# An fp32 transformer block on one core: the MLP in two phases through a DRAM buffer, with fc2 as seven Strassen products

### What does this kernel compute?

```python
def rmsnorm(x, g, d):
    n = jnp.linalg.norm(x, axis=-1, keepdims=True)
    return x / jnp.maximum(n, EPS) * d ** 0.5 * g
def modulate(x, scale, shift):
    return x * (1.0 + scale[:, None, :]) + shift[:, None, :]
mod = jax.nn.silu(c) @ ada_w.T + ada_b
shift_msa, scale_msa, gate_msa, shift_mlp, scale_mlp, gate_mlp = jnp.split(mod, 6, axis=-1)
gate_msa = jnp.tanh(gate_msa)
gate_mlp = jnp.tanh(gate_mlp)
h = modulate(rmsnorm(x, g1, D), scale_msa, shift_msa)
...
o = o @ proj_w.T + proj_b
x = x + gate_msa[:, None, :] * o
h2 = modulate(rmsnorm(x, g2, D), scale_mlp, shift_mlp)
m = jax.nn.gelu(h2 @ fc1_w.T + fc1_b, approximate=True) @ fc2_w.T + fc2_b
x = x + gate_mlp[:, None, :] * m
```

### What was edited?

The MLP stage is cut into two phases. In the first, fc1 runs over all entries in nine blocks (two of two entries, seven of four), so that a matmul has 256 or 512 moving columns. One step takes two hidden tiles, m and m + 9; the low pass of the 64 features left over (576 = 4 x 128 + 64) is a matmul on 64 rows for each tile, one on the upper and one on the lower half of the rows. ScalarE applies the GELU to both tiles, VectorE makes the four Strassen sums of the activations (four further operations), and the seven left operands, 128 x 896 values for a pair of entries, go to a DRAM buffer. In the second phase, for each pair of entries and each of nine steps, these 448 KB are read back, ScalarE makes the high part, VectorE the low part, and TensorE runs 7 products of 3 passes with 288 moving columns, into seven banks. After the ninth step one ScalarE copy and seven VectorE operations combine the products, and gate, bias and residual follow. The weights arrive in another layout from the host, fc2's Strassen sums are made on VectorE, and fc2's weights are loaded later, in the course of the first phase. Most tiles of the second phase lie in the memory of tiles of the first. Core of the diff:

```diff
-EARLY_TILES = 2
+MP = MT // 2
+EARLY = 2
...
+    g_d = nc.dram_tensor("gelu_sums", [PAIRS, MP, P, 7 * T], F32, kind="Internal").ap()
...
+def load_w1_pair(sp, pair, n, fc1_w, fc1_tail, landed):
+    _, _, _, raw, x_raw = pair
+    sp.dma_start(raw[:, :, :, :].rearrange("p a k n -> p (a k n)"), fc1_w[n]).then_inc(landed, 16)
+    for i in range(2):
+        sp.dma_start(x_raw[i * TAIL:(i + 1) * TAIL, :, :].rearrange("p a n -> p (a n)"), fc1_tail[n]
                      ).then_inc(landed, 16)
...
+    BLOCKS = [(0, 2), (2, 2)] + [(b, 4) for b in range(4, B, 4)]
+    LAST = len(BLOCKS) - 1
+    STEPS = len(BLOCKS) * MP
+    MADE = B - 2
+    ALL = 2 * STEPS
...
-        act_hi = sb("act_hi", [P, 2, 2 * T], F32R)
-        act_lo = sb("act_lo", [P, 2, 2 * T], F32R)
-        z_ps = ps("z_ps", [P, 2, 2, BANK])
-        f_ps = ps("f_ps", [P, 2, BANK])
+        g = [at(f"g_{i}", [P, 2, 7, T], F32, g_at + i * G_BYTES) for i in range(2)]
+        acc = ctx.enter_context(nc.psum_tensor("acc", [P, 8, BANK], F32))
+        PRODUCTS = ((0, 6), (5, 7), (4, 4), (1, 5), (2, 2), (6, 3), (3, 0))
+        P1, P6, P5, P7, P2, P3, P4 = (acc[:, bank, 0:NH] for _, bank in PRODUCTS)
+        a_f = [at(f"a_f_{i}", [P, 7, T], F32, o) for i, o in enumerate((x_at, x_at + C_BYTES, tail_at))]
+        a_hi = [at(f"a_hi_{i}", [P, 7, T], F32R, o)
+                for i, o in enumerate((h0_at[0], h_at[1] + W2_BYTES, h_at[0] + C_BYTES))]
+        a_lo = [at(f"a_lo_{i}", [P, 7, T], F32R, o) for i, o in enumerate((h0_at[1], h_at[0], h_at[0] + 2 * C_BYTES))]
...
+        def x_plan(blk):
+            if blk == LAST:
+                return []
+            first, count = BLOCKS[blk + 1]
+            places = ((1, 3, 4), (4, 6, 7)) if blk == 0 else tuple((2 * i, 2 * i + 1, 2 * i + 2) for i in range(count))
+            return [(first + i,) + places[i] for i in range(count)]
+        W2_EARLY = {(3, 2): 0, (4, 2): 1, (5, 2): 2, (LAST, 0): 3, (LAST, 2): 4, (LAST, 4): 5, (LAST, 6): 6}
...
         @block.sync
         def _(sp):
+            def load_a(p, k):
+                sp.dma_start(a_f[k % 3][:, :, :].rearrange("p a b -> p (a b)"),
+                             g_d[bass.ds(p, 1), k, :, :].rearrange("a p s -> (a p) s")).then_inc(a_in[k % 3], 16)
...
+                    sp.wait_ge(s_step, 4 * q + 4)
+                    pairs = count // 2
+                    sp.dma_start(g_d[first // 2:first // 2 + pairs, n, :, :].rearrange("a p s -> p a s"),
+                                 g[q % 2][:, 0:pairs, :, :].rearrange("p a s t -> p a (s t)")).then_inc(g_out[q % 2], 16)
...
+                for k in range(MP):
+                    if not (last and k + 3 >= MP):
+                        sp.wait_ge(a_split, MP * p + k + 1)
+                        load_a(p + (k + 3) // MP, (k + 3) % MP)
+                    if not first:
+                        if k == 4:
+                            store_out(p - 1, 0)
+                        if k == 6:
+                            store_out(p - 1, 1)
+                        if k == 7:
+                            load_rows(p)
+            run_pairs(sp, pair)
...
         @block.tensor
         def _(pe):
-            hi_passes = [(0, h_hi, k) for k in range(KF)] + [(1, h_hi, k) for k in range(KF)] + [(2, h_hi, KF)]
-            lo_passes = [(0, h_lo, k) for k in range(KF)] + [(2, h_lo, KF)]
-            passes = hi_passes + lo_passes
-            def fc1(p, m):
-                weights, at = tile_at(m)
-                for n, (w, a, k) in enumerate(passes):
-                    if m == 0 and n == len(hi_passes) and not (isinstance(p, int) and p == 0):
-                        pe.wait_ge(h_split, p)
-                    ins = nc.tensor.matmul(f_ps[:, m % 2, 0:2 * T], weights[w][:, at, :] if k == KF else weights[w][:, at, k, :],
-                                           a[:, k, :, :], start=(n == 0), stop=(n == len(passes) - 1))
-                ins.then_inc(f_done, 1)
-            def fc2(m):
-                (_, _, _, w2_hi, w2_lo, *_), at = tile_at(m)
-                for i in range(2):
-                    tok = slice(i * T, (i + 1) * T)
-                    for n, (a, w) in enumerate(((act_hi, w2_hi), (act_hi, w2_lo), (act_lo, w2_hi))):
-                        for c in range(2):
-                            ins = nc.tensor.matmul(z_ps[:, i, c, 0:NH], a[:, m % 2, tok], w[:, at, c * NH:(c + 1) * NH],
-                                                   start=(m == 0 and n == 0), stop=(m == MT - 1 and n == 2))
-                ins.then_inc(z_step, 1)
+            def fc1(blk, n):
+                hi, lo, count = h_of(blk)
+                w_hi, w_lo, w_x, _, _ = w1[n]
+                bank = 2 * ((blk * MP + n) % 2)
+                for t in range(2):
+                    dst = acc[:, bank + t, 0:count * T]
+                    passes = [(w_hi[:, t, k, :], hi[:, k, 0:count, :]) for k in range(KF)]
+                    passes += [(w_lo[:, t, k, :], hi[:, k, 0:count, :]) for k in range(KF)]
+                    passes += [(w_x[:, t, :], hi[:, KF, 0:count, :])]
+                    passes += [(w_hi[:, t, k, :], lo[:, k, 0:count, :]) for k in range(KF)]
+                    for i, (w, a) in enumerate(passes):
+                        nc.tensor.matmul(dst, w, a, start=(i == 0), stop=False)
+                for t in range(2):
+                    rows = slice(t * TAIL, (t + 1) * TAIL)
+                    nc.tensor.matmul(acc[:, bank + t, 0:count * T], w_x[rows, t, :], lo[rows, KF, 0:count, :],
+                                     start=False, stop=True).then_inc(f_done, 1)
+            for blk, (first, count) in enumerate(BLOCKS):
+                xs = x_plan(blk)
+                if blk > 0:
+                    pe.wait_ge(h_split, first + count - 2)
+                for n in range(MP):
+                    q = blk * MP + n
+                    if blk == 0 and n >= EARLY:
+                        pe.wait_ge(w1_split, n - EARLY + 1)
+                    if q >= 2:
+                        pe.wait_ge(gelu_done, 2 * (q - 1))
+                    fc1(blk, n)
+                    for b, _, t, _ in xs:
+                        if n == t:
+                            x_transposed(b)
+            bank_free = (None, 1, 2, 4, 5, 6, 7)
             def pair(p, first, last):
-                if not first:
-                    pe.wait_ge(h_hi_made, p)
-                for m in range(MT + 1):
-                    if m < MT:
-                        if first and m >= EARLY_TILES:
-                            pe.wait_ge(w_split, m - EARLY_TILES + 1)
-                        if not (first and m < 2):
-                            pe.wait_ge(gelu_done, p * MT + m - 1)
-                        fc1(p, m)
-                    if m >= 1:
-                        if m == 1 and not first:
-                            pe.wait_ge(gated, 2 * p)
-                        pe.wait_ge(act_split, p * MT + m)
-                        fc2(m - 1)
-                    if not last:
-                        for i in range(2):
-                            if m == TRANSPOSE_AT[i]:
-                                x_transposed(2 * p + 2 + i)
+                for k in range(MP):
+                    if first:
+                        pe.wait_ge(w2_split, k + 1)
+                    pe.wait_ge(a_split, MP * p + k + 1)
+                    _, w_lo, w_hi = w2[k]
+                    for i, (s, bank) in enumerate(PRODUCTS):
+                        if k == 0 and not first:
+                            if i == 0:
+                                pe.wait_ge(p1_made, p)
+                            else:
+                                pe.wait_ge(post, 7 * p - 7 + bank_free[i])
+                        if k == 0 and first:
+                            if i == 0:
+                                pe.wait_ge(x_squared, MADE)
+                                pe.wait_ge(h_made, KT * MADE)
+                            elif bank < 4:
+                                pe.wait_ge(gelu_done, ALL - 2 if bank >= 2 else ALL)
+                        for j, (a, w) in enumerate(((a_hi, w_hi), (a_hi, w_lo), (a_lo, w_hi))):
+                            ins = nc.tensor.matmul(acc[:, bank, 0:NH], a[k % 3][:, s, :], w[:, s, :],
+                                                   start=(k == 0 and j == 0), stop=(k == MP - 1 and j == 2))
+                        if k == MP - 1:
+                            ins.then_inc(prod_done, 1)
+                    if k < MP - 1:
+                        ins.then_inc(z_step, 1)
...
         @block.scalar
         def _(act):
+            def gelu(blk, n, t):
+                q = blk * MP + n
+                pairs = BLOCKS[blk][1] // 2
+                if t == 0:
+                    act.wait_ge(f_done, 2 * q + 2)
+                    if q >= 2:
+                        act.wait_ge(g_out[q % 2], 16 * (q // 2))
+                m = t * MP + n
+                nc.scalar.activation(g[q % 2][:, 0:pairs, 2 * t:2 * t + 2, :].rearrange("p a s t -> p a (s t)"),
```

(202 more changed lines are left out.)

314 lines of the change are left out of this document (162 added, 152 removed).

### What did one profiled run look like?

The page is one execution under the profiler, slowest core; times in us unless marked ns, Lnnn a source line. Parts: engine busy times, 40 slices in busy tenths (PEclk is TensorE's granted clock), DMA queues, the critical chain, the costliest instruction groups (busy, mean ns, idle before and its releaser), DMA issues.

```text
span 1804.9 us, 40000 instructions
## 1 busy us (share of the span) xinstructions
PE 1761.8 (98%) x13868; PEld 1689.8 (94%) x13868; DVE 1011.3 (56%) x2618; ACT 841.6 (47%) x2134; POOL 503.0 (28%) x740
## 2 busy tenths in 40 slices
PE   6999999999999999997999999999999999999998
PEld 3799999999999999986999999999999999999998
DVE  4888888888888888885623333333333333332332
ACT  5777777777777777775522222222222222222221
POOL 1355565555555556550000000000000000000000
PEclk9999999999999999998999999999999999999999
DMA  9401111111111111117321012101110121012101
GB/s 271 127 28 52 52 52 52 52 47 38 46 52 52 52 52 52 53 54 208 100 67 59 20 52 65 59 20 52 65 59 20 51 65 59 22 50 65 59 21 45
DMA packets 68534, 111.52 MB, mean 62 GB/s; under 512 B 7552, under 2 KB 29196, under 8 KB 68496
## 3 DMA queue, kind: packets, MB, share of 16 engines
q1 hardware_dynamic: 68496, 111.03, 19.6%
HBM read 91.91 MB, written 19.10 MB: 62 GB/s over the span
## 4 chain that ended last, share of the span: by engine, by line
PE 51%; SPq 2%; DMA 0%; DVE 0%; issue 0%; ACT 0%; DVEq 0%; ACTq 0%
PE f_ps L1285 26%; PE z_ps L1295 25%; PE x_ps L1272 1%; SPq L114 1%; SPq L110 1%; DMA x_in<-x_after_attention 0%; SPq L116 0%; DVE w_lo_other L132 0%; DVE act_lo L1409 0%; DVE res L1400 0%; DVE gate L1426 0%; SPq L1231 0%; SPq L1235 0%; SPq L1233 0%; DVE w_lo_other L135 0%
## 5 line engine op out<-in xcount | busy, mean ns | idle before, releaser
L1358 ACT ACTIVATE act_f<-f_ps,fc_b 128x256 f32<-128x256 f32 x288 | 136.4, 474 | 702.4 <-PE f_ps L1285 701.3
L1407 DVE CAST act_hi<-act_f 128x256 fp32r<-128x256 f32 x288 | 96.3, 335 | 602.6 <-ACT act_f L1358 602.6
L1090 POOL TENSOR_TENSOR rpow<-ssg,minus_half 128x8 f32<-128x8 f32 x128 | 222.4, 1737 | 312.0 <-DVE ssg L995 312.0
L1438 POOL TENSOR_TENSOR x_r<-x_r,minus_half 128x1 f32<-128x1 f32 x30 | 16.5, 550 | 842.9 <-DVE x_r L1378 842.9
L1295 PE MATMUL z_ps<-w_hi_other,act_hi 128*128 128x288 f32 x1024 | 220.5, 296 | 3.5 <-DVE act_lo L1409 3.5
L1295 PE MATMUL z_ps<-w_hi_other,act_lo 128*128 128x288 f32 x1024 | 220.3, 296 | 0.0
L1295 PE MATMUL z_ps<-w_lo_other,act_hi 128*128 128x288 f32 x1024 | 219.0, 294 | 0.0
L732 ACT ACTIVATE pr<-ts_ps,neg_max 128x128 f32<-128x128 f32 x512 | 145.5, 367 | 97.0 <-DVE neg_max L950 97.0
L1285 PE MATMUL f_ps<-h_hi,w_hi_other 128*128 128x256 f32 x1024 | 166.9, 285 | 3.0 <-DVE w_lo_other L135 3.0
L1295 PEld LDWEIGHTS z_ps<-w_lo_other,act_hi 128*128 128x128 f32 x1024 | 164.7, 189 | 0.0
L1285 PE MATMUL f_ps<-h_lo,w_hi_other 128*128 128x256 f32 x1024 | 164.6, 283 | 0.0
(11 more groups left out here) (180 smaller groups left out, 3858.5 us busy)
## 6 DMA issues: line engine op xcount, KB each, us to landing
xin<-x_dram SPq DMA_DIRECT2D x32, 288.0 KB, 2.9
xres<-x_dram SPq DMA_DIRECT2D x32, 288.0 KB, 3.2
gate<-gate_msa_rows SPq DMA_DIRECT2D x32, 288.0 KB, 4.0
x_after_attention<-x SPq DMA_DIRECT2D x32, 288.0 KB, 2.1
res<-x_after_attention SPq DMA_DIRECT2D x32, 288.0 KB, 5.0
bias<-gated_fc_bias_rows SPq DMA_DIRECT2D x32, 288.0 KB, 5.6
gate<-gate_mlp_rows SPq DMA_DIRECT2D x32, 288.0 KB, 6.0
out_dram<-res SPq DMA_DIRECT2D x32, 288.0 KB, 2.1
```

The source lines that it names most:

```text
L1090: nc.gpsimd.tensor_tensor(rpow[:, :], ssg[:, :], minus_half[:, :], ALU.pow).then_inc(qk_pow, 1)
L1358: nc.scalar.activation(act_f[:, :], f_ps[:, m % 2, 0:2 * T], ACT.Gelu_apprx_tanh, bias=fc1_b[:, m:m + 1]).then_inc(gelu_done, 1)
L1407: nc.vector.tensor_copy(act_hi[:, m % 2, :], act_f[:, :]).then_inc(act_hi_made, 1)
```

### What were the times without the change?

| what | value |
|---|---|
| time, median of 3 runs | 1812.02 us |
| the profiled execution: its own time | 1806.71 us |
| the profiled execution: span in the trace | 1804.9 us |
| granted TensorE clock, share of full | 0.994 |
| PE busy | 1761.8 us (98%), 13868 matmuls |
| DVE busy / ACT busy / POOL busy | 1011.3 us (56%) / 841.6 us (47%) / 503.0 us (28%) |
| HBM read / written | 91.91 MB / 19.10 MB, 62 GB/s over the span |
| chain that ended last: fc2 matmuls / fc1 matmuls of the MLP | 26% on the line of fc1 (L1285), 25% on the line of fc2 (L1295) |

### What was predicted before the run?

TensorE's matmul stream was taken as the bound; savings of 58 us in fc2, 19 in fc1 and 10 at the start, less 11 and 10 us added, gave about 66 us net: 1812 to 1745 us, range 1710 to 1800.

### Faster or slower?

Faster: a run takes 0.93% less time than it did.

The changed kernel takes 1795.53 us, the median of 5 runs (1791.15 to 1796.84), against 1812.02 us before (5 runs): a ratio of 0.9907, 95% interval [0.9882, 0.9931]. That is 16.5 us less, a quarter of the 67 us that were forecast. The profiled execution has a span of 1789.3 us.

The account below looks back on a forecast made before the run.

Parts of the forecast that it names:

- fc2 at 0.133 us a matmul, 403 us in all: Second phase: 144 steps of 21 matmuls at 0.133 us each take 403 us against 461 us before, 58 less.
- The time follows the matmul stream, as five steps of lookahead (three read buffers, three split ones) cover bursts: MLP stage: TensorE stays the bound; DMA needs 254 GB/s in phase two; at 200 GB/s about 1850 us, held unlikely.
- Some 11 us at pairs' ends for VectorE's chain that frees the seven banks: Each pair's end in phase two: the chain freeing the banks ends slightly late, adding 0.7 us x 15 = 11 us.
- fc1 from 481 to 462 us: First phase: 63 steps of about 6.4 us and 18 short ones of about 3.3 us give 462 us, 19 less.
- 10 us less at the start: Start, 820 to 880 us: TensorE's 11.7 us idle should shrink by some 10 us, since fc2's weights no longer compete.
- 10 us for the change of phase and the tail: Between the two phases and at the kernel's end: the change of phase and the longer tail add 10 us.

### Why the forecast direction held and its size did not

The main cause: the Strassen products did take their 12.5% off fc2's matmuls, but most of the gain was given back, and the largest part of it, 37.9 us, by the order of loads in the second phase. The kernel went from 1812.0 to 1795.5 us; with only the row loads of a pair (residual, bias and gate) spread over its steps, the same bytes and the same arithmetic take 1757.7 us.

- **fc2 at 0.133 us a matmul, 403 us in all: right.** Where nothing stalls (in a kernel with the row loads spread, with fc1's left-over features on all 128 rows, and with the row loads of the first pair moved back; 1400 to 1700 us), 2263 matmuls take 300 us, 0.1326 us each, so 3024 take 401 us, against 461 us before.
- **The time follows the matmul stream, as five steps of lookahead (three read buffers, three split ones) cover bursts: wrong, and this is the step that failed.** Bandwidth was judged rightly: 254 GB/s were estimated, and 259 GB/s flow without a stall once the order is changed. The lookahead was rightly counted, too: five steps held 13.9 us. But bursts were weighed as bytes, and the chain that the five steps must cover was not added up. At a pair's end SyncE, which issues every load, waited for the output store (1.4 us in the pair that was followed) and then spent 3.3 us on six row loads, so that it issued the next activation load 2.7 us after its buffer came free; behind the rows that load took 8.19 us instead of 4.6. With the two splits before it and the two behind it the chain was 15.4 us long, and TensorE idled for 1.54 us. It waited 26.3 us in 14 such places, and its clock fell behind some of them (to 0.79 over the 8 us behind one). With the row loads left out instead of spread the kernel took 1758.7 us, 1.1 us off the spread loads: order, not bytes.
- **Some 11 us at pairs' ends for VectorE's chain that frees the seven banks: not seen.** With the loads spread, TensorE waits for nothing behind the change of phase, though that chain is the same. TensorE did wait at pairs' ends, but for loads: that the term stood in the right place was luck.
- **fc1 from 481 to 462 us: mis-sized.** A step took 6.55 us, not 6.4, and a short one 3.62, not 3.3: 63 x 6.55 + 18 x 3.62 = 478 us, so fc1 saved 3 us, not 19. The full matmuls came in below the estimate, 5.91/26 = 0.227 us for 512 columns where 0.231 to 0.238 were estimated. The loss lies in the half-row tails, the low pass of the 64 left-over features as one matmul on the upper and one on the lower half of the rows: the two run at once, but they take about as long as two full ones (0.43 against 0.46 us), and the weight loads beside them no longer run ahead. With these matmuls on all 128 rows a step took 6.34 us and the kernel 1782.5 us, 13.0 us less.
- **10 us less at the start: not seen.** From 820 to 880 us TensorE idled 7.6 us instead of 11.7, but the clock was lower, 0.70 and 0.91 in the first two stretches of 20 us where it had been 0.86 and 1.00. The clock's share is 20 x (0.30 + 0.09) = 7.8 us against 2.8 us, which together with the idle time is no gain.
- **10 us for the change of phase and the tail: too little.** TensorE waited 12.6 us at the change, since the first pair's next activation load stood behind the last stores' landing and six row loads; the clock was then granted at 0.50 and 0.73 for two stretches of 5 us. With that wait and those loads moved back the kernel took 1788.2 us, 7.4 us less, and TensorE waited 5.8 us there.

With the spread row loads, the matmuls on all 128 rows and the reordered change of phase together the kernel takes 1739.1 us, 6 us below the forecast of 1745. The arithmetic of the matmuls was right; the price of the order of the new loads, of the half rows and of the clock was not in it. That the two times lie so close is in part luck: the 10 us at the start were not gained, and the 11 us at pairs' ends were not paid.

The page "DMA: Bandwidth & Descriptors" of the Trainium skill (Anatomy of one DMA — SWDGE (gpsimd) path) says that DMA engines do not wait on semaphores: the issuing sequencer waits, before dispatch. The trace agrees for the loads that SyncE issues: SyncE waited 33.5 us in 15 places for output stores, and an activation load whose buffer was free at 1501.31 us was issued at 1504.03 us, behind such a wait and the row loads that follow it in the program.

### What carries over to other kernels?

When a change puts a just-in-time stream of loads on an engine that also stores results and loads other rows, go through that engine's program in order: a wait in it can delay every load behind it, and the lookahead must cover wait, issue, the queue ahead and the conversions together, not the bandwidth alone. Spread loads to where their own buffers come free, each behind its last reader. Price a matmul on half of the rows by what the next matmul does, not by its own length.

### What did the runs show that was not expected?

Two half-row matmuls that start together free TensorE after 0.43 us, two full ones after 0.46 us, and the half rows cost 0.21 us more in the step behind them (6.12 us for 26 matmuls, against 5.91 us where transposes stand between). On full rows a weight load starts while a matmul on the same rows runs (0.22 us ahead of its own matmul); next to half rows it does not. TensorE's waits cost more than their length: the profiled execution of a kernel without the 26.3 us of waits at pairs' ends was 35.1 us shorter. The granted clock had stood at 0.79 over the 8 us behind one wait of 2.7 us, and it was 1.00 from 1400 to 1740 us once the waits were gone; an estimated 4.5 us of the difference are the clock's.
